# The softmax denominators' reciprocal: from ScalarE (Ln, Exp) to VectorE for seven of eight head pairs

## The diff under test

For pj = 0 to 6 the two Ln and two Exp of ScalarE are replaced by two reciprocals of VectorE on the same row, behind the same copies. For pj = 7 all stays as it was. The broadcast, the multiplication and their places in the queues are unchanged.

```diff
                 ph.drain("vector")
-                ph.wait("scalar", s_aev, ps_o_free_chk[idx])
-                for r2 in range(2):
-                    ph.op("scalar", lambda e, si=pi * 2 + r2:
-                          e.activation(stage_sb[si][64:65, :], stage_sb[si][64:65, :], AF.Ln))
-                ph.drain("scalar")
-                for r2 in range(2):
-                    ph.op("scalar", lambda e, si=pi * 2 + r2:
-                          e.activation(stage_sb[si][64:65, :], stage_sb[si][64:65, :], AF.Exp,
-                                       scale=-1.0),
-                          inc=s_rec)
+                if pj == NP - 1:
+                    ph.wait("scalar", s_aev, ps_o_free_chk[idx])
...
+                else:
+                    for r2 in range(2):
+                        ph.op("vector", lambda e, si=pi * 2 + r2:
+                              e.reciprocal(stage_sb[si][64:65, :], stage_sb[si][64:65, :]),
+                              inc=s_rec)
                 rec_chk = s_rec.n
```

More of the change, by code:

```diff
@@ L887, in build_nc @@
                 ph.drain("vector")
-                ph.wait("scalar", s_aev, ps_o_free_chk[idx])
-                for r2 in range(2):
-                    ph.op("scalar", lambda e, si=pi * 2 + r2:
-                          e.activation(stage_sb[si][64:65, :], stage_sb[si][64:65, :], AF.Ln))
-                ph.drain("scalar")
-                for r2 in range(2):
-                    ph.op("scalar", lambda e, si=pi * 2 + r2:
-                          e.activation(stage_sb[si][64:65, :], stage_sb[si][64:65, :], AF.Exp,
-                                       scale=-1.0),
-                          inc=s_rec)
+                if pj == NP - 1:
+                    ph.wait("scalar", s_aev, ps_o_free_chk[idx])
+                    for r2 in range(2):
+                        ph.op("scalar", lambda e, si=pi * 2 + r2:
+                              e.activation(stage_sb[si][64:65, :], stage_sb[si][64:65, :],
+                                           AF.Ln))
+                    ph.drain("scalar")
+                    for r2 in range(2):
+                        ph.op("scalar", lambda e, si=pi * 2 + r2:
+                              e.activation(stage_sb[si][64:65, :], stage_sb[si][64:65, :],
+                                           AF.Exp, scale=-1.0),
+                              inc=s_rec)
+                else:
+                    for r2 in range(2):
+                        ph.op("vector", lambda e, si=pi * 2 + r2:
+                              e.reciprocal(stage_sb[si][64:65, :], stage_sb[si][64:65, :]),
+                              inc=s_rec)
                 rec_chk = s_rec.n
```

## What the kernel has to compute

```python
scores = jnp.einsum('bhqd,bhkd->bhqk', q * scale, k * scale)
weights = jax.nn.softmax(scores.astype(jnp.float32), axis=-1).astype(scores.dtype)
out = jnp.einsum('bhqk,bhkd->bhqd', weights, v)
```

## The kernel as it stood

| | |
|---|---|
| time, median of 2 runs | 4324.01 us (4322.57 to 4325.44) |
| the profiled execution: its time | 4329.24 us |
| the profiled execution: span of its slowest core | 4327.6 us |
| TensorE busy with matmuls, share of the span | 69% |
| ScalarE busy, share of the span | 61% |
| VectorE busy, share of the span | 24% |
| exps of the scores (L858): busy, count | 2188.1 us, 2048 |

### Profiler output for the unedited kernel

How to read it: one execution, slowest core, us unless ns; L and a number is a source line. 1 busy time by engine, 2 the same in 40 slices (tenths; PEclk the granted TensorE clock), 3 DMA queues, 4 the chain that set the end, 5 groups by cost and what they waited for, 6 DMA issues and landing times.

```text
span 4327.6 us, 40329 instructions; the slowest of 8 cores (4310.6 to 4327.6 us)
## 1 busy us (share of the span) xinstructions
PE 2988.8 (69%) x12324; PEld 890.7 (21%) x12324; DVE 1045.1 (24%) x1841; ACT 2623.9 (61%) x2899; POOL 107.7 (2%) x201
## 2 busy tenths in 40 slices
PE   0477678777777777777777777777777776266675
PEld 0133232111111111111111111111111111122232
DVE  3456551000111111111111111111111113254544
ACT  3200005888788787788787877877787883033333
POOL 1000100000000000000000000000000000100000
PEclk9999889999999999999999999999999997589898
DMA  7512223000000100100100010000101002624241
GB/s 183 133 44 46 51 49 51 3 9 18 14 27 11 35 25 15 38 15 20 36 15 20 19 35 15 26 30 15 29 10 35 21 15 68 105 49 96 50 98 59
DMA packets 173286, 176.74 MB, mean 41 GB/s; under 512 B 112656, under 2 KB 137232, under 8 KB 173088
## 3 DMA queue, kind: packets, MB, share of 16 engines
q1 hardware_dynamic: 145792, 100.71, 10.1%
q0 software_dynamic: 22688, 65.07, 6.0%
q10 hardware_dynamic: 4608, 8.39, 0.5%
HBM read 96.49 MB, written 67.14 MB: 38 GB/s over the span
## 4 chain that ended last, share of the span: by engine, by line
PE 43%; ACT 29%; DVE 9%; issue 9%; SPq 3%; DMA 3%; DVEq 3%; ACTq 2%; POOL 0%; POOLq 0%
ACT exp_sb L858 24%; PE ps_o L848 17%; PE ps_sc L782 10%; PE ps_sc L356 6%; PE ps_sc L509 3%; SPq L1038 3%; DVEq L44 2%; PE ps_w L629 2%; PE ps_bcj L907 2%; PE ps_k L1123 1%; PE ps_wo L1097 1%; ACT stage L895 1%; ACTq L44 1%; DMA wk_sb<-wk 1%; DVE sq_sb L311 1%
## 5 line engine op out<-in xcount | busy, mean ns | idle before, releaser
L858 ACT ACTIVATE exp_sb<-ps_sc,bias_cols 128x1024 bf16<-128x1024 f32 x2048 | 2188.1, 1111 | 577.2 <-PE ps_sc L782 570.0
L848 PE MATMUL ps_o<-exp_sb,v_sb 128*65 128x512 bf16 x3968 | 1272.0, 404 | 656.7 <-ACT exp_sb L858 582.4
L782 PE MATMUL ps_sc<-qtc_sb,kT_sb 64*128 64x512 bf16 x4096 | 837.5, 406 | 1.1 <-DVE v_sb L519 1.1
L848 PEld LDWEIGHTS ps_o<-exp_sb,v_sb 128*65 128x65 bf16 x3968 | 291.2, 112 | 1236.4 <-issue 1231.7
L885 DVE COPY stage<-ps_o 65x512 f32<-65x512 f32 x128 | 82.2, 682 | 1595.3 <-PE ps_o L871 1595.3
L782 PEld LDWEIGHTS ps_sc<-qtc_sb,kT_sb 64*128 64x128 bf16 x4096 | 196.9, 93 | 921.5 <-issue 921.5
L916 DVE TENSOR_TENSOR attnb<-stage,ps_bcj 64x512 bf16<-64x512 f32 x128 | 87.6, 685 | 824.6 <-PE ps_bcj L907 822.6
L402 ACT ACTIVATE nmag_sb<-prod_sb 1x8 f32<-1x8 f32 x1 | 0.2, 208 | 372.5 <-DVE prod_sb L398 372.5
L1097 PE MATMUL ps_wo<-wrt_sb,xrT_sb 128*128 128x512 bf16 x512 | 131.2, 419 | 134.0 <-DVE xkT_sb L1078 82.4
L1157 PE MATMUL ps_wo<-wvt_sb,kact_sb 128*128 128x512 bf16 x512 | 133.4, 423 | 118.9 <-DVE gg_sb L1178 106.6
L629 PE MATMUL ps_w<-wo_sb,at_sb 128*128 128x512 bf16 x512 | 146.3, 437 | 73.5 <-DVE wo_sb L637 64.0
(11 more groups left out here) (116 smaller groups left out, 1687.7 us busy)
## 6 DMA issues: line engine op xcount, KB each, us to landing
x_sb<-x SPq DMA_DIRECT2D x64, 512.0 KB, 5.0
x_h<-x1r_sb POOLq DMA_DIRECT2D x32, 512.0 KB, 3.1
x1c_sb<-x_h POOLq DMA_DIRECT2D x8, 2048.0 KB, 18.4
out<-ob_sb SPq DMA_DIRECT2D x8, 2048.0 KB, 10.8
xa_h<-xa_sb ACTq DMA_DIRECT2D x32, 256.0 KB, 4.8
qt_h<-qstage POOLq DMA_DIRECT2D x64, 128.0 KB, 2.3
qtc_sb<-qt_h SPq DMA_DIRECT2D x16, 512.0 KB, 5.1
attn_h<-attnb SPq DMA_DIRECT2D x128, 64.0 KB, 2.5
```

Of the source, the lines that this page charges most:

```text
L782: e.matmul(ps_sc[:, (bp + r2) * 512:(bp + r2 + 1) * 512], kT_sb[lo:lo + 64, pj * S + kt * 128: pj * S + (kt + 1) * 128], qtc_sb[lo:lo + 64 ...
L848: e.matmul(ps_o[r2][0:65, :], v_sb[:, (kt - 1) * HW + hh * 65: (kt - 1) * HW + hh * 65 + 65], exp_sb[:, (bpo + r2) * 512:(bpo + r2 + 1) * ...
L858: e.activation(exp_sb[:, bp * 512:(bp + 2) * 512], ps_sc[:, bp * 512:(bp + 2) * 512], AF.Exp, bias=bias_cols[:, pj:pj + 1], scale=0.125),
```

## Expected

ScalarE's exp stream was taken to set the attention stage's pace. Taking its stop and Ln/Exp off 56 pair ends gains 4.3 us each, 241 us: 4324 - 241 = 4083; predicted 4085 us, 8 in 10 between 4055 and 4145.

## Measured

Run time went down by 6.1%.

The changed kernel takes 4060.0 to 4062.2 us where the kernel before took 4324.01 us: ratio 0.9388, 95% interval 0.9374 to 0.9401, 264 us less at 4060 us. The profiled execution took 4060.74 us, with spans of 4039.3 to 4059.0 us. In some executions one half of the chip ran at a lower clock and took longer, up to 4342 us for the changed kernel; they are left out of the times and ratios given here.

A forecast was written before the change was run, and what follows sets the result against it.

The forecast's parts named there:

- the third exp of the new pair: Next pair's third exp, behind VectorE's copies and matmuls, starts near 2049.4 and not 2053.73: 4.3 us a pair, 241 us.
- the reciprocals fit: Two reciprocals on idle VectorE end before the broadcast matmul needs them, if one takes under 3.8 us.
- A late broadcast: Rival, some lateness 35%: slow divide delays the broadcast; 4.3 us each costs 60 us (4140), eight copies 150 us (4230).
- a further 0.4 us a pair: Comes back if the slower matmuls behind TensorE's pause at the pair's end disappear too; some 0.4 us a pair.
- the price of lateness: Cost of the broadcast waiting for reciprocals of 4.3 us each: 1.1 us late, costing 60 us (4140 us).

## Looking back

### Why the prediction was right, and which term was too small

**The main cause.** Before, ScalarE's queue held the old pair's reciprocal (two Ln, two Exp) ahead of the next pair's exps. ScalarE, which paces the stage, stood still for VectorE's copies, 2.39 us a pair, and then worked 2.28 us on one row, while TensorE, with two score tiles made, stood still for 4.87 us and fell to the lower clock (granted clock 0.50 of 1.00). The change takes this out of 56 of 64 pair ends. Counted from one pair's copies to the next pair's, a pair without output-projection matmuls (a plain pair below) went from 43.24 us, the most frequent length, to 38.31 us where the clock holds, 4.93 us less, and 56 pairs gave 264 us, 4.7 us on average.

**What the 4.93 us consist of.** Three parts, in this order of taking them away:

| kernel | a plain pair | difference |
|---|---|---|
| before (clock falls) | 43.24 us | |
| before, TensorE's pause filled with unread matmuls (clock holds) | 41.79 us | 1.45: the clock |
| Ln and Exp on ScalarE, behind the second exp (clock holds) | 39.55 us | 2.24: the place in the queue |
| changed kernel: Ln and Exp gone from ScalarE (clock holds) | 38.31 us | 1.24: the rest of the work |

So most of the 4.93 us lay in the place of the work and in the clock that fell with it; of the 2.28 us of work itself 1.24 us still counted at the better place. Moved behind the second exp of the next pair, with nothing given to VectorE, the kernel took 4148 us, 176 us less than before, of 264 in all. With the work on VectorE but ScalarE's stop for the copies put back, it took 4177 us, 117 us more than without the stop.

**Right: the third exp of the new pair is what still waits.** It was said to start 4.3 us earlier than before, held only by VectorE's copies and the matmuls behind them. It starts 2.56 us after the copies begin and not 6.69, 4.13 us earlier, and the remaining wait is 1.14 us.

**Right: the reciprocals fit.** The limit was put at 3.8 us for one, from the distance between the end of the copies and the broadcast; one takes 3.315 us, and the two end 1.28 us before TensorE reaches the broadcast. Cut to one element, so that the other 511 denominators stay uninverted, they leave the time where it is (4058 to 4064 us). A late broadcast had been given 35%, for reciprocals of 4.3 us or of eight copies, 5.1 us. No trace showed the length beforehand, so that they fit was a guess that held. The Trainium skill, "VectorE: DVE Perf Modes", section "First, the fixed hardware budget", says that the divide is iterative with a repeat count of 8. The trace shows the reciprocal about five times as long as a copy of the same 512 elements per partition (3315 ns for 0.64 us, half of the 1.28 us of two), so here the repeat count is not the ratio of the times.

**Mis-sized: the clock, which made the prediction 25 us too long.** The forecast counted 241 us, 4.3 us a pair, and left a further 0.4 us a pair, from faster matmuls behind the third exp, outside its sum as an "if". From the third exp to the next copies most plain pairs took 36.55 us before (43.24 - 6.69), and they take 35.75 us after where the clock holds (38.31 - 2.56): 0.8 us. In the pair whose end the forecast was read from it is only 0.3 us (42.71 - 6.69 - 35.75). Over all 56 pairs the gain behind the third exp is about 0.6 us a pair (264 - 56 x 4.13 = 33 us), since in some pairs of the changed kernel the clock falls even so. With the 0.4 us counted the sum would have been 4061 us, but by luck: 10 us too much for the third exp and 11 us too little for the clock cancel. The measured time lies 5 us above the lower end of the stated range, 4055 to 4145 us.

**Mis-sized too: the price of lateness.** It was put at one to one, 60 us for 1.1 us a pair; its own figures, two reciprocals of 4.3 us in the 7.68 us from the end of the copies to the broadcast, give 0.9 us and 52 us. With a third reciprocal that nothing reads the broadcast waited 2.27 us and a plain pair lost 3.2 us, since the clock came down behind the wait (0.58 on average) and the matmuls there took 1.06 us a pair for about 0.6; the kernel took 4258 us. Had the reciprocals been late, the forecast for that case would have been too low.

### What to carry to other kernels

In an engine that paces the kernel, an instruction that waits for another engine holds everything queued behind it: look at what stands behind the wait, and put such work where its input is ready and the engine has a hole, before moving it elsewhere. Count a stall on TensorE with the slower matmuls behind it. When work goes to an idle engine, what counts is whether it ends before its reader asks, so read that distance from the timeline and set the measured length of the work against it.

### What the runs showed of the hardware that was not expected

A reciprocal of VectorE on one partition took 3315 ns for 512 elements and 144 ns for one, 6.2 ns for each further element ((3315 - 144) / 511); the copies of 65 x 512 elements took 0.64 us each.

The clock does not answer to the length of one pause alone. Below are two pairs of the changed kernel on core 5, both with a pause of 1.39 us. In the first the granted clock behind it is 0.58 on average, and the matmuls take 1.06 us a pair:

```profile
922.88 0.59 PE L848 MATMUL ps_o<-exp_sb,v_sb 128*65 128x512 bf16 x2 [1.39 <-ACT exp_sb L858]
...
923.91 1.06 PE L848 MATMUL ps_o<-exp_sb,v_sb 128*65 128x512 bf16 x2
924.08 1.11 ACT L858 ACTIVATE exp_sb<-ps_sc,bias_cols 128x1024 bf16<-128x1024 f32 x1 [1.31 <-PE ps_sc L782]
```

In the second the clock stays at 1.00, and they take 0.62 us or less:

```profile
962.17 0.59 PE L848 MATMUL ps_o<-exp_sb,v_sb 128*65 128x512 bf16 x2 [1.39 <-ACT exp_sb L858]
...
963.01 0.62 PE L848 MATMUL ps_o<-exp_sb,v_sb 128*65 128x512 bf16 x2
963.18 2.12 ACT L858 ACTIVATE exp_sb<-ps_sc,bias_cols 128x1024 bf16<-128x1024 f32 x2 [1.13 <-PE ps_sc L782]
```

The stretches behind the two pauses, in the columns length, busy us and count of TensorE, its weight loads, VectorE, ScalarE and GpSimd, granted clock, DMA share and GB/s:

```profile
923.00:926.00 3.00, 3.00 (x10) 0.58 (x8) 3.00 (x2) 1.49 (x2) 0.00 (x0) 0.58 0.01 3
963.00:966.00 3.00, 2.42 (x14) 0.65 (x12) 3.00 (x2) 2.66 (x3) 0.00 (x0) 1.00 0.00 0
```

The first of the two pairs took 39.29 us, the next pair in the row, which kept the clock, 38.31. What decides between them was not tried.
